# Masking VectorE's score tiles straight from PSUM, three score banks, and row maxima over 512 columns for the first two heads

### What does this kernel compute?

```python
# layer 2
logits = jnp.einsum('bhqd,bhkd->bhqk', q, k) / np.sqrt(DK)
logits = logits + jnp.log(jnp.clip(adj, ADJ_MIN, None))[:, None, :, :]
attn = jax.nn.softmax(logits, axis=-1)
out = jnp.einsum('bhqk,bhkd->bhqd', attn, v)
...
# layer 3
logits = jnp.einsum('bhnd,bhmd->bhnm', q, k) / math.sqrt(Hd)
logits = logits + (2.0 * adj - 1.0)
weights = jax.nn.softmax(logits, axis=-1)
weights = weights * (0.25 + 0.75 * adj)
weights = weights / jnp.maximum(weights.sum(axis=-1, keepdims=True), 1e-06)
attended = jnp.einsum('bhnm,bhmd->bhnd', weights, v)
```

### What was edited?

Four things are changed together.

- For the tiles that VectorE masks, ScalarE writes the exponential in place, into its PSUM bank, and VectorE multiplies each half of 512 columns from PSUM by the mask into the SBUF ring. One operation over 1024 columns in SBUF becomes two over 512, each with one input in PSUM. GpSimd's tiles are as before.
- The score halves, and the small transposes of the maxima, rotate over three banks (4, 5, 7); VectorE's tiles in heads 6 and 7 rotate over banks 0 to 3 in their place. All heads' value products share bank 6, so the sums of one head have to be copied out before the next head's products start.
- For heads 0 and 1, GpSimd first makes the difference of the two halves of the keys. The first matmul then gives the difference of the halves of the scores, ScalarE takes its relu into a small SBUF tile (`lead`, bf16), and VectorE adds the second half from PSUM and takes the maximum in one operation over 512 columns: max(a, b) = b + relu(a - b).
- The head loops of all engines are unrolled, since banks depend on the head.

```diff
+SCORE_BANKS = (4, 5, 7)
+LATE_BANKS = (0, 1, 2, 3)
+VALUE_BANK = 6
...
@@ TensorE, scores for the exponentials @@
-                        pe.wait_ge(exp_done, att(b, layer, h, 2 * T, 2 * t + c - 1))
+                        wait_bank(b, layer, ("scores", h, t, c))
                         for m in range(2):
-                            last = nc.tensor.matmul(ps[64 * m:64 * m + 64, 4 + c, :],
+                            last = nc.tensor.matmul(ps[64 * m:64 * m + 64, BANKS["scores", h, t, c], :],
...
@@ TensorE, scores for the maxima @@
+                    keys = k_diff[0:AUG - 1, n, :] if leads and c == 0 else k_aug[0:AUG - 1, n, c * HALF:(c + 1) * HALF]
...
@@ TensorE, products with the values @@
                 if t == 0:
-                    pe.wait_ge(o_out, att(b, layer, h, 1, -1))
+                    pe.wait_ge(o_out, att(b, layer, (0, h), 1, 0))
...
@@ ScalarE @@
-                        if c == 0:
-                            act.wait_ge(pv_done, att(b, layer, h, T, t - RING + 1))
-                        nc.scalar.activation(probs[:, t % RING, c * HALF:(c + 1) * HALF], ps[:, 4 + c, :], ACT.Exp,
-                                             scale=DK ** -0.5).then_inc(exp_done, 1)
+                        scores_t = ps[:, BANKS["scores", h, t, c], :]
+                        if t in DVE_TILES[h]:
+                            nc.scalar.activation(scores_t, scores_t, ACT.Exp, scale=DK ** -0.5).then_inc(exp_done, 1)
+                        else:
+                            if c == 0:
+                                act.wait_ge(pv_done, att(b, layer, (0, h), T, t - RING + 1))
+                            nc.scalar.activation(probs[:, t % RING, c * HALF:(c + 1) * HALF], scores_t, ACT.Exp,
+                                                 scale=DK ** -0.5).then_inc(exp_done, 1)
...
+            def take_lead(b, layer, h, t):
+                if t in LEAD_TILES.get(h, ()):
+                    act.wait_ge(diff_done, (b * 2 + layer) * LEADS + leads_before(h, t) + 1)
+                    nc.scalar.activation(lead[:, t % 2, :], ps[:, 2 * (t % 2), :], ACT.Relu).then_inc(lead_ready, 1)
...
@@ VectorE @@
-                        dve.wait_ge(exp_done, att(b, layer, h, 2 * T, 2 * t + 2))
-                        p = probs[:, t % RING, :]
-                        nc.vector.tensor_tensor(p, p, mask[:, t, :], ALU.mult).then_inc(masked_dve, 1)
+                        dve.wait_ge(pv_done, att(b, layer, (0, h), T, t - RING + 1))
+                        dve.sem_inc(passed, 1)
+                        for c in range(2):
+                            dve.wait_ge(exp_done, att(b, layer, (0, h), 2 * T, 2 * t + c + 1))
+                            cut = slice(c * HALF, (c + 1) * HALF)
+                            nc.vector.tensor_tensor(probs[:, t % RING, cut], ps[:, BANKS["scores", h, t, c], :],
+                                                    mask[:, t, cut], ALU.mult).then_inc(masked_dve, 1)
...
+                if t in LEAD_TILES.get(h[1], ()):
+                    dve.wait_ge(lead_ready, (b * 2 + layer) * LEADS + leads_before(h[1], t) + 1)
+                    dve.sem_inc(passed, 1)
+                    nc.vector.tensor_tensor_reduce(lead[:, t % 2, :], lead[:, t % 2, :], ps[:, 2 * (t % 2) + 1, :], 1.0,
+                                                   LOWEST, ALU.add, ALU.max, row_max_bf[i][:, t:t + 1])\
+                      .then_inc(max_done, 1)
+                    return
...
@@ GpSimd @@
+                    for h in LEAD_TILES:
+                        pool.wait_ge(aug_loaded[h], b * AUG_COUNT + 16 * AUG_DMAS * (layer + 1))
+                        pool.sem_inc(passed, 1)
+                        nc.gpsimd.tensor_tensor(k_diff[0:AUG - 1, h, :], k_aug[0:AUG - 1, h, 0:HALF],
+                                                k_aug[0:AUG - 1, h, HALF:N], ALU.subtract).then_inc(k_diff_ready, 1)
```

More of the change, by code:

```diff
@@ L49, in masks_before, with leads_before, bank_plan @@
     return sum(len(tiles[g]) for g in range(h)) + tiles[h].index(t)
+LEAD_TILES = {0: tuple(range(T)), 1: tuple(range(T))}
+LEADS = sum(len(tiles) for tiles in LEAD_TILES.values())
+def leads_before(h, t):
+    return sum(len(LEAD_TILES.get(g, ())) for g in range(h)) + LEAD_TILES[h].index(t)
+SCORE_BANKS = (4, 5, 7)
+LATE_BANKS = (0, 1, 2, 3)
+VALUE_BANK = 6
+def bank_plan():
+    order = [("rows", 0)]
+    for h in range(H):
+        for t in range(T):
+            if t == 2 and h < H - 1:
+                order.append(("rows", h + 1))
+            order += [("scores", h, t, 0), ("scores", h, t, 1)]
+    banks, previous, user, taken = {}, {}, {}, {SCORE_BANKS: 0, LATE_BANKS: 0}
+    for item in order:
+        late = item[0] == "scores" and item[1] >= H - 2 and item[2] in DVE_TILES[item[1]]
+        ring = LATE_BANKS if late else SCORE_BANKS
+        banks[item] = ring[taken[ring] % len(ring)]
+        taken[ring] += 1
+        previous[item] = user.get(banks[item])
+        user[banks[item]] = item
+    return banks, previous
+BANKS, PREVIOUS = bank_plan()
 EARLY_EXPS = (1, 2, 5, 6)
@@ L141, in build @@
         key_row = sb("key_row", [P, N])
+        k_diff = mask_exp[:, :, :].rearrange("p r n -> p (r n)").bitcast(BF16).rearrange("p (h n) -> p h n", h=H)
+        lead = sb("lead", [P, 2, HALF], BF16)
         q_t = region_q[:, 0:C * N].rearrange("p (c n) -> p c n", c=C)
@@ L181, in build @@
         ones = sb("ones", [P, P])
-        minus_one = sb("minus_one", [H, N], BF16)
+        minus_one = sb("minus_one", [4 * H, N // 4], BF16)
         minus_ones = sb("minus_ones", [P, 1])
@@ L241, in build @@
         g3_ready = sem("g3_ready")
+        k_diff_ready = sem("k_diff_ready")
+        diff_done = sem("diff_done")
+        lead_ready = sem("lead_ready")
         nat_done = sem("nat_done")
@@ L586, in attend, with wait_bank @@
                     last.then_inc(av_done, 1)
-            def head(b, layer, h, i, scores_two_ahead, first=False):
-                for t in range(T):
[L592 to L598, removed]
+            def wait_bank(b, layer, item):
+                before = PREVIOUS[item]
+                if before is None:
+                    if BANKS[item] in LATE_BANKS:
+                        pe.wait_ge(max_done, att(b, layer, (0, H), T, 0))
+                elif before[0] == "rows":
+                    pe.wait_ge(rows_taken, att(b, layer, (0, before[1]), 1, 1))
+                elif before[2] in DVE_TILES[before[1]]:
+                    wait_masked(pe, b, layer, *before[1:])
+                else:
+                    pe.wait_ge(exp_done, att(b, layer, (0, before[1]), 2 * T, 2 * before[2] + before[3] + 1))
@@ L599, in head @@
+            def head(b, layer, h):
+                for t in range(T):
+                    if t == 2 and h < H - 1:
+                        rows_of_maxima(b, layer, h + 1)
+                    if h < H - 2:
+                        scores_for_maximum(b, layer, (0, h + 2), t)
                     if t == 0:
-                        pe.wait_ge(max_row_in[i], max_rows_in(b, layer, ahead(h, 2), i))
+                        pe.wait_ge(max_row_in[h % 2], max_rows_in(b, layer, (0, h + 2), h % 2))
                     for c in range(2):
-                        if c == 1 and rows_now:
-                            pe.wait_ge(rows_taken, att(b, layer, ahead(h), 1, 1))
@@ L604, in head @@
-                        if c == 1 and first and t == 0:
-                            pe.wait_ge(rows_taken, att(b, layer, h, 1, 1))
-                        pe.wait_ge(exp_done, att(b, layer, h, 2 * T, 2 * t + c - 1))
+                        wait_bank(b, layer, ("scores", h, t, c))
                         for m in range(2):
-                            last = nc.tensor.matmul(ps[64 * m:64 * m + 64, 4 + c, :],
-                                                    k_aug[0:AUG, number(h), t * P + 64 * m:t * P + 64 * m + 64],
-                                                    q_aug[0:AUG, number(h), c * HALF:(c + 1) * HALF],
+                            last = nc.tensor.matmul(ps[64 * m:64 * m + 64, BANKS["scores", h, t, c], :],
+                                                    k_aug[0:AUG, h, t * P + 64 * m:t * P + 64 * m + 64],
+                                                    q_aug[0:AUG, h, c * HALF:(c + 1) * HALF],
@@ L614, in head @@
                     if t >= LAG:
-                        with_values(b, layer, h, i, t - LAG)
-                    elif not first:
-                        with_values(b, layer, ahead(h, -1), 1 - i, T - LAG + t)
+                        with_values(b, layer, h, t - LAG)
+                    elif h:
+                        with_values(b, layer, h - 1, T - LAG + t)
             def scores_for_maximum(b, layer, h, t, wait=True):
@@ L646, in with_values @@
                             r = 2 * DK * kind + DK * c
-                            last = nc.tensor.matmul(ps[r:r + DK, 6 + i, :], values_and_one[:, kind * DK:(kind + 1) * DK],
```

(90 more changed lines are left out.)

44 lines of the change are left out of this document (21 added, 23 removed).

### What does the profiler show before the change?

One profiled execution on the slowest core, in us unless ns is written; L12 is line 12 of the kernel. 1 busy time (PEld: TensorE's weight loads), 2 busy tenths in 40 slices (PEclk: granted clock), 3 DMA queues, 4 the chain that ended last, 5 costly groups with the idle time before them and its releaser, 6 DMA issues.

```text
span 4585.5 us, 68139 instructions
## 1 busy us (share of the span) xinstructions
PE 4136.0 (90%) x21040; PEld 2164.9 (47%) x21040; DVE 3426.2 (75%) x4480; ACT 2071.7 (45%) x3638; POOL 1991.4 (43%) x1032
## 2 busy tenths in 40 slices
PE   7998899988999889998899898998989989899898
PEld 6534365343753437433374334743347433474334
DVE  3798837987379874898648986489855898558894
ACT  3264532645336543364533644236443465434553
POOL 1174701746027560275503655036540465404563
PEclk9998999989999899998999989999999999998999
DMA  3201102011020110201111011110111101111010
GB/s 107 71 17 33 49 20 64 17 33 49 24 61 16 34 48 29 58 15 35 47 34 54 15 35 49 35 52 12 38 49 35 50 12 38 51 38 46 10 40 14
DMA packets 106003, 176.33 MB, mean 38 GB/s; under 512 B 27232, under 2 KB 50016, under 8 KB 105632
## 3 DMA queue, kind: packets, MB, share of 16 engines
q1 hardware_dynamic: 105632, 171.69, 13.0%
HBM read 83.12 MB, written 8.39 MB: 20 GB/s over the span
## 4 chain that ended last, share of the span: by engine, by line
PE 39%; issue 24%; DVE 17%; POOL 16%; ACT 2%; DVEq 0%; POOLq 0%; ACTq 0%
POOL region_p L1379 13%; PE ps L532 11%; PE ps L584 8%; PE ps L524 8%; DVE row_max_bf L1124 8%; PE ps L742 4%; DVE region_p L1118 3%; PE ps L625 3%; PE ps L573 2%; DVE sums_t L1087 2%; POOL rstd L1389 1%; PE ps L609 1%; POOL y_t L1441 1%; POOL y L1451 1%; PE ps L503 1%
## 5 line engine op out<-in xcount | busy, mean ns | idle before, releaser
L1379 POOL TENSOR_TENSOR region_p<-region_p,mask 128x1024 f32<-128x1024 f32 x608 | 1546.0, 2560 | 455.2 <-ACT region_p L864 454.9
L864 ACT ACTIVATE region_p<-ps 128x512 f32<-128x512 f32 x2048 | 1112.3, 595 | 783.0 <-PE ps L609 781.1
L1124 DVE TENSOR_REDUCE row_max_bf<-ps 128x1 bf16<-128x1024 f32 x1024 | 1196.2, 1214 | 69.9 <-PE ps L625 66.5
L653 PE MATMUL ps<-region_p,shelf 128*64 128x512 f32 x3584 | 930.0, 598 | 11.4 <-POOL region_p L1379 11.4
L1118 DVE TENSOR_TENSOR region_p<-region_p,mask 128x1024 f32<-128x1024 f32 x416 | 812.8, 1957 | 33.1 <-ACT region_p L864 31.5
L625 PE MATMUL ps<-region_k,region_q 96*64 96x512 bf16 x4096 | 666.4, 413 | 72.2 <-DVE row_max_bf L1124 69.6
L609 PE MATMUL ps<-region_q,region_k 97*64 97x512 bf16 x4096 | 674.0, 403 | 2.7 <-ACT region_p L864 1.0
L1389 POOL TENSOR_TENSOR rstd<-var_eps,minus_half 128x2 f32<-128x2 f32 (+1 forms) x160 | 113.8, 711 | 974.3 <-DVE var_eps L1067 974.3
L625 PEld LDWEIGHTS ps<-region_k,region_q 96*64 96x64 bf16 x4096 | 203.9, 114 | 630.8 <-DVE row_max_bf L1124 385.2
L609 PEld LDWEIGHTS ps<-region_q,region_k 97*64 97x64 bf16 x4096 | 233.4, 113 | 423.7 <-ACT region_p L864 204.6
L653 PEld LDWEIGHTS ps<-region_p,shelf 128*64 128x64 f32 x3584 | 249.3, 138 | 162.3 <-POOL region_p L1379 22.5
(11 more groups left out here) (153 smaller groups left out, 4836.9 us busy)
## 6 DMA issues: line engine op xcount, KB each, us to landing
mask<-in_adj SPq DMA_DIRECT2D x64, 512.0 KB, 7.0
mask<-in_adj_t SPq DMA_DIRECT2D x64, 512.0 KB, 3.4
y_t<-o_raw SPq DMA_DIRECT2D x224, 64.0 KB, 2.0
sums_t<-o_raw SPq DMA_DIRECT2D x224, 64.0 KB, 2.0
region_q<-region_p SPq DMA_DIRECT2D x192, 64.0 KB, 2.0
region_k<-region_p SPq DMA_DIRECT2D x192, 64.0 KB, 2.0
region_q<-sums_t SPq DMA_DIRECT2D x192, 64.0 KB, 2.0
region_k<-sums_t SPq DMA_DIRECT2D x192, 64.0 KB, 2.0
```

The costliest lines, as they stand in the source:

```text
L653: last = nc.tensor.matmul(ps[64 * c:64 * c + 64, 6 + i, :], values_and_one, probs[:, t % RING, c * HALF:(c + 1) * HALF], start=(t == 0), s ...
L864: nc.scalar.activation(probs[:, t % RING, c * HALF:(c + 1) * HALF], ps[:, 4 + c, :], ACT.Exp, scale=DK ** -0.5).then_inc(exp_done, 1)
L1124: nc.vector.tensor_reduce(row_max_bf[i][:, t:t + 1], flat[:, (t % 2) * N:(t % 2 + 1) * N], AX.X, ALU.max)\
L1379: nc.gpsimd.tensor_tensor(p, p, mask[:, t, :], ALU.mult).then_inc(masked_pool, 1)
```

### How long did it take before?

| | before |
|---|---|
| time, median of 3 | 4585.36 us |
| profiled execution, its own time | 4587.35 us |
| span of the profiled execution | 4585.5 us |
| TensorE matmuls busy | 4136.0 us (90%) |
| VectorE busy | 3426.2 us (75%) |
| ScalarE busy | 2071.7 us (45%) |
| GpSimd busy | 1991.4 us (43%) |
| row maxima on VectorE (L1124), 1024 of them | 1196.2 us, 1214 ns each |
| masks on VectorE (L1118), 416 | 812.8 us, 1957 ns each |
| masks on GpSimd (L1379), 608 | 1546.0 us, 2560 ns each |

### What was predicted before the run?

The prediction took VectorE to set the pace in the heads, with TensorE the limit in heads 0 to 5 after the change. 4585 - 30 (heads 0 to 5) - 50 (heads 6 and 7) - 10 (lead) gave about 4495 us, range 4415 to 4560.

### Faster or slower?

The edit saved 1.7% of the run time.

| | before | after |
|---|---|---|
| median of 4 runs each | 4585.78 us | 4506.78 us |
| profiled execution, its own time | 4587.35 us | 4507.2 us |
| span of the profiled execution | 4585.5 us | 4505.4 us |
| TensorE matmuls busy | 4136.0 us | 4099.7 us |
| VectorE busy | 3426.2 us | 3033.0 us |

The ratio after to before is 0.9826, with a 95% interval of 0.9809 to 0.9843: 79 us faster. First the page of the changed kernel, the groups of its fifth part that touch the attention (busy and mean ns of one, then the idle time before them and what ended it).

What follows compares the result with a forecast made beforehand.

Steps and rivals of the forecast that it cites:

- What bound the kernel in the heads: Heads: VectorE sets the pace, busy 16.00 of 16 us, its masks 1.97 us each against 1.21 without a GpSimd operation.
- Heads 0 to 5: VectorE falls from about 14.8 to 13.6 us a head, TensorE limits at 13.8; 0.3 us a head gained, 30 us.
- the one value bank: Heads 0 to 5: TensorE should stall a little at the single bank for value products; no separate size given.
- The stall behind a masked tile: Heads 0 to 5: TensorE stalls some 0.3 us at each of three tiles, score banks being held until VectorE masks them.
- Heads 6 and 7: End of each stage: VectorE's eight masks fall from 14.38 to 11.2 us; 3.2 us, 16 times, 50 us gained.
- four extra banks keep TensorE from stalling: Heads 6 and 7: four extra banks prevent TensorE stalls, beside the 3.2 us a stage gained; no size of its own.
- The lead: Lead stretch: about 1.0 us a tile against 1.13, first tile about 1 us later for the key difference; 10 us gained.
- The way to slower: Held banks and one value bank stall TensorE over 1 us a head beyond VectorE's gain, 128 times: about 4640 us; slower 0.09.

### Why was the prediction right in sum and wrong in its terms?

What bound the kernel in the heads was VectorE, full to 16.00 of 16 us, with masks stretched by GpSimd. That part was right, and the traces give it cleanly. Of the 416 masks before, the 16 that overlapped no GpSimd operation took 1.21 to 1.23 us, the 400 others 1.99 on average and up to 3.38. Of the 832 half masks that read PSUM after the change, 827 overlapped one, and all took between 0.62 and 0.69. The Trainium skill, page "SBUF — State Buffer", section "Who interferes with whom", says that a VectorE instruction with two SBUF inputs contends with a GpSimd instruction that reads SBUF, and that one with at most one SBUF input outside the two-port modes does not; both halves of that are seen here.

**The main cause of the 79 us** is this escape from contention. With VectorE's masks alone put back into SBUF, and every other part of the change kept, the kernel took 4581.93 us, a ratio of 0.9989 to before: 75 of the 79 us gone. VectorE's mask of a tile went from 1.95 to 1.27 us of its time, and GpSimd's from 2.56 to 2.39. It came in full only together with the four banks that heads 6 and 7 borrow: without those, and with the escape kept, the kernel took 4559.66 us, and only 27 us of the gain over the kernel before were left. The parts therefore do not add up; each is worth what it is beside the others.

**The step that failed was where the time comes back.** The prediction gave heads 0 to 5 a gain of 30 us and heads 6 and 7 one of 50.

- Heads 0 to 5. The forecast was that TensorE becomes the limit at about 1.72 us a tile and loses 0.3 us at each of VectorE's three tiles and a little at the one value bank, for a net gain of 0.3 us a head. These terms do not give 0.3: from VectorE's 14.8 us a head to TensorE's 13.8, less three times 0.3, leaves 0.1, before the value bank. The four middle head periods in fact became 0.25 us longer each (14.79 to 15.04, 16 us in all), the next 0.9 us, and only the start, up to tile 2 of head 1, gave 15 us back. The stall behind a masked tile was 0.16 us at tiles 5 and 7, less than priced. What the sum did not have was the transpose of the next head's maxima. It takes a bank in the rotation right behind a VectorE tile, so that both halves of tile 2 wait for both masks of tile 1: 0.76 us at that tile with the transpose itself. With the transpose moved to tile 4, and nothing else, a middle head took 14.71 us and the kernel 4452.93. Nor did the sum have the wait of the first tile of head 6, which borrows a bank, for VectorE's last maximum: 0.56 us a stage. The value bank did cost nothing that shows in heads 0 to 5.
- Heads 6 and 7. Forecast 3.2 us a stage, from VectorE's own masks (14.38 to 11.2 us, eight at 1.4). Measured 5.3, from tile 2 of head 6 on. The mechanism held and the term was mis-sized, twice. The 14.38 us are seven masks and the last 0.14 us of an eighth, cut off by the window; all eight took 16.43 us, so the sum set eight new masks against little more than seven old ones. And a mask of two halves takes 1.27 us, not 1.4, as the halves overlap. The seven masks fell from 14.24 to 8.85 us, 5.4 us, close to the 5.3 a stage measured, and VectorE went from full (30.96 of 31 us) to 20.93 of 26. TensorE's waits for VectorE's masks, ahead of the value products of head 7, fell from 57.0 us to 4.6. GpSimd's side is there too: its masks had grown to 3.2 us each (16.13 us for five), and TensorE's waits for them fell from 14.2 us to 6.0. No run separates the two sides. That "four extra banks keep TensorE from stalling" was right, and is worth more than it sounded: with heads 6 and 7 on the three banks the kernel took 53 us more than with the change whole, 40 of them in one wait of 2.5 us a stage at the second tile of head 7. Against it stands the one value bank, which the forecast took for a little: the products of head 7 wait 16.4 us in 8 of the stages, and those of other heads 5.1 in all, for the sums of the head before to be copied out.
- The lead, in which the maxima of heads 0 and 1 are made. Forecast 10 us, from 1.0 us a tile in place of 1.13 and a start delayed by 1 us. For 16 tiles in 16 stages these terms give 17 us, and the sum took 10. Measured: 29.4 us shorter, 13.3 us given back ahead of it, 16.1 net. The pace came out at 1.0 us a tile as forecast; TensorE's wait for the difference of the keys was 1.4 us a stage. Without the 512-column maxima the kernel took 4530.92 us, so the part is worth 24 us, some of it in the first tiles of head 0.
- The way to slower was that banks held behind the maxima, and the one value bank, cost over 1 us a head more than VectorE gives back. The held banks are real, and with the transpose among them are why the middle heads lost, but by a quarter of a microsecond each.

The two errors nearly cancel: 45 us too much for heads 0 to 5 (forecast 30 gained, measured 15 lost from the first score matmul to tile 2 of head 6) and 35 too little for the end (50 against 85). That the sum came out near was luck to that extent.

Is the gain only a better clock? Over the whole span the granted clock stood at 0.50 (1.2 GHz) for 557 us before and 406 after. But with VectorE's masks alone back in SBUF it stood there for 496 us, 61 less than before, and the time was the old one to 5 us. At the end of the stages, counted from tile 2 of head 5, these are 78.5 us in the 16 ends before and 23.9 after. But within one kernel the length hardly follows it. Before, that stretch in layer 2 took 51.82 us with 3.4 us at 0.50 and 51.84 with 6.8. After, it took 47.28 with none and 47.89 with 3.4. So within one kernel it moved a stage by about 0.6 us at most, of the 4 to 5 that were gained. Whether the fuller TensorE kept the clock up, or the other way about, no run tells.

### What carries over to other kernels?

When two engines work on the same buffers and both are nearly full, look for operations whose length varies with the same shape, and price the change on both engines. Moving one input to PSUM bought 0.7 us a tile on one and 0.17 on the other. A buffer that is freed by a later engine than before needs more copies: list, for each slot of the rotation, who frees it, and keep small extra users such as a transpose away from the slots that free last. Where such a change moves the sum as forecast, compare stage by stage all the same: here moving one small transpose by two tiles gave 54 us more. And where a window is to give the price of a number of operations, check that they lie in it whole.

### What did the runs show that I had not expected?

- Both sides of the contention pay. GpSimd's masks fell by 7% with no change to them, and in the stretch where both engines were full they had grown from 2.36 to 3.2 us.
- An exponential written in place into PSUM costs ScalarE no more than one written to SBUF: 580 against 596 ns.
- The addition with maximum over 512 columns (L1191) is followed by a second small instruction of 0.08 to 0.09 us that writes the result; the pair starts every 0.61 us when nothing holds it up (1311.27 and 1311.88), about half of the 1.13 us between the starts of two reductions over 1024 columns in the kernel before.
